# Eleven instead of twelve blocks in the MLP's first product, and the attention's output projection as three rounded products

### Which function is being tuned?

```python
def _layer(x, wqkv, qs, ksc, wo, lg, lb, w1, b1, w2, b2):
    ...                                   # q, k: norms and rotary; HEADS = 8, DIM_HEAD = 64, INNER = 512
    o = local_attention(q, k, v)          # softmax over this window of 128 tokens and the one before
    o = o.transpose(0, 2, 1, 3).reshape(b, n, INNER)
    x = x + o @ wo                        # wo: 512 x 256
    h = shift_token(x)
    mu = h.mean(-1, keepdims=True)
    var = h.var(-1, keepdims=True)
    h = (h - mu) / jnp.sqrt(var + 1e-05) * lg + lb
    h = h @ w1 + b1                       # w1: 256 x 1364, HID = 682
    a, g = jnp.split(h, 2, axis=-1)
    h = a * jax.nn.gelu(g, approximate=False)
    x = x + h @ w2 + b2                   # w2: 682 x 256
    return x

s = _L0_attn_ref(xn, ...)
g = _silu(_L0_ffn_ref(xn, ...))           # two layers
x = x + s * g
```

### Which lines change?

The MLP's first product had six blocks of 128 hidden columns for the values and six for the gates, the last of each six holding 42 columns and zeros. Now the last block of the values and the last of the gates share one block: the values' 42 columns at 0, the gates' 42 columns at 64. ScalarE and VectorE read and write half of the partitions there. The bias `b2` becomes one more row of `w2`, against a row of ones in `hid`, and GpSimd's addition of it (`x1b`) is gone.

`weigh` now scales the values' bank in place. ScalarE rounds the bank to the high half of `oT` (`oh`), VectorE subtracts it for the low half (`low_out`), and `out_projection` makes three rounded products per block. `wo` is cut into halves once per layer, in iterations 1 and 33. In both orders of VectorE `low_out` stands between `knorm` (in even iterations `gate_read` too) and the low half of the turned queries.

```diff
 HIDP = HC * P
 TAIL = HID - (HC - 1) * P
+TAIL_ROW = P // 2
+GATE0 = HC
+W1_BLOCKS = 2 * HC - 1
...
         wqkv_s, wqkv_in = sb_halves("wqkv_s", [P, 2, DC, 3 * E])
-        wo_s = sb("wo_s", [P, E // P, D])
-        w1_s = sb("w1_s", [P, DC, 2 * HIDP])
+        wo_s, wo_in = sb_halves("wo_s", [P, 2, E // P, D])
+        w1_s = sb("w1_s", [P, DC, W1_BLOCKS * P])
         w2_s = sb("w2_s", [P, HC, D])
-        b2_s = sb("b2_s", [P, D])
...
         row_inv = sb("row_inv", [P, H])
         pT = sb("pT", [P, len(STEP_HEADS), 4, P])
-        oT = sb("oT", [P, HP, P])
+        oT = sb("oT", [P, 2, HP, P])
         row_invT = sb("row_invT", [P, HP, P])
         x1 = sb("x1", [P, 2, D])
         x1_shift = sb("x1_shift", [P, 2, P])
-        x1b = sb("x1b", [P, 2, D])
...
             def load_wo(l):
-                sp.dma_start(wo_s[:, :, :], wo[l].rearrange("(c p) n -> p c n", p=P)).then_inc(wo_loaded, 16)
+                sp.dma_start(wo_in[:, 1, :, :], wo[l].rearrange("(c p) n -> p c n", p=P)).then_inc(wo_loaded, 16)
             def load_w1(l):
-                w1_v = w1[l].rearrange("(c p) (a n) -> p c a n", p=P, a=2)
-                w1_t = w1_s[:, :, :].rearrange("p c (a n) -> p c a n", a=2)
-                for a in range(2):
-                    sp.dma_start(w1_t[:, :, a, 0:HID], w1_v[:, :, a, :]).then_inc(w1_loaded, 16)
+                w1_v = w1[l].rearrange("(c p) n -> p c n", p=P)
+                full, tail_at = (HC - 1) * P, (HC - 1) * P + TAIL_ROW
+                sp.dma_start(w1_s[:, :, 0:HID], w1_v[:, :, 0:HID]).then_inc(w1_loaded, 16)
+                sp.dma_start(w1_s[:, :, GATE0 * P:GATE0 * P + full], w1_v[:, :, HID:HID + full]).then_inc(w1_loaded, 16)
+                sp.dma_start(w1_s[:, :, tail_at:tail_at + TAIL], w1_v[:, :, HID + full:2 * HID]).then_inc(w1_loaded, 16)
             def load_w2(l):
                 sp.dma_start(w2_s[:, 0:HC - 1, :],
                              w2[l][0:(HC - 1) * P, :].rearrange("(m p) n -> p m n", p=P)).then_inc(w2_loaded, 16)
                 sp.dma_start(w2_s[0:TAIL, HC - 1, :], w2[l][(HC - 1) * P:HID, :]).then_inc(w2_loaded, 16)
-
-            def load_b2(l):
-                sp.dma_start(b2_s[:, :], everywhere(b2[l])).then_inc(b2_loaded, 16)
+                sp.dma_start(w2_s[TAIL_ROW:TAIL_ROW + 1, HC - 1, :], b2[l].unsqueeze(0)).then_inc(w2_loaded, 16)
...
             pool.memset(v_loc[:, :, :], 0.0).then_inc(setup_pool, 1)
             pool.memset(k_prev[0:1, :], 0.0).then_inc(setup_pool, 1)
+            pool.wait_ge(pads_zeroed, PADS)
+            pool.wait_ge(setup_pool, POOL_SETUP - 1)
+            pool.memset(hid[TAIL_ROW:P, HC - 1, :], 1.0).then_inc(setup_pool, 1)
             pool.wait_ge(setup_pool, POOL_SETUP)
...
                     root(inv_norm[:, proj.parity, 0:H], sq_clip[:, 0:H], H).then_inc(proj_pool.done("invq"), 1)
-                if att_u is not None:
-                    if window(att_u).low == 0:
-                        pool.wait_ge(b2_loaded, 16 * (layer(att_u) + 1))
-                    pool.wait_ge(att_dve.sem, att_dve.at("x1", att_u))
-                    pool.tensor_tensor(x1b[:, att_u.parity, :], x1[:, att_u.parity, :], b2_s[:, :],
-                                       ALU.add).then_inc(att_pool.done("x1b"), 1)
                 if i.low == UNITS:
...
                 copy(halved(wqkv_s[:, 0, :, cols]), wqkv_in[:, 1, :, cols]).then_inc(setup_act.done(f"{name}_{l}"), 1)
+            def cut_wo(l):
+                act.wait_ge(wo_loaded, 16 * (l + 1))
+                copy(halved(wo_s[:, 0, :, :]), wo_in[:, 1, :, :]).then_inc(setup_act.done(f"wo_{l}"), 1)
+
             def exps(step, a):
...
                 bias = b1_cols(layer(m))
                 act.wait_ge(mlp_pe.sem, mlp_pe.at("ga", m))
-                for j in range(4, HC):
-                    ins = act.activation(gel[:, j, :], mlp_bank[0][:, (j - 4) * P:(j - 3) * P], ACT.Gelu,
-                                         bias=bias[:, HC + j:HC + j + 1])
-                ins.then_inc(mlp_act.done("ga"), 1)
+                act.activation(gel[:, HC - 2, :], mlp_bank[0][:, 0:P], ACT.Gelu, bias=bias[:, 2 * HC - 2:2 * HC - 1])
+                act.activation(gel[0:TAIL_ROW, HC - 1, :], mlp_bank[0][TAIL_ROW:P, P:2 * P], ACT.Gelu,
+                               bias=bias[TAIL_ROW:P, 2 * HC - 1:2 * HC]).then_inc(mlp_act.done("ga"), 1)
...
                         act.wait_ge(att_pe.sem, att_pe.at("pv", a))
                     copy(v_loc[:, proj.parity, :], proj_bank[:, :]).then_inc(proj_act.done("v"), 1)
+                if a is not None:
+                    act.wait_ge(att_dve.sem, att_dve.at("o", a))
+                    copy(halved(oT[:, 0, :, :]), att_bank[1][:, :].rearrange("p (g i) -> p g i", g=HP))\
+                        .then_inc(att_act.done("oh"), 1)
                 if m is not None:
...
                 dve.wait_ge(att_act.sem, att_act.at("inv", a))
                 dve.wait_ge(att_pe.sem, att_pe.at("pv", a))
-                dve.tensor_tensor(oT[:, :, :], att_bank[1][:, :].rearrange("p (g i) -> p g i", g=HP),
-                                  row_invT[:, :, :], ALU.mult).then_inc(att_dve.done("o"), 1)
+                values = att_bank[1][:, :].rearrange("p (g i) -> p g i", g=HP)
+                dve.tensor_tensor(values, values, row_invT[:, :, :], ALU.mult).then_inc(att_dve.done("o"), 1)
+
+            def low_out(a):
+
+                dve.wait_ge(att_act.sem, att_act.at("oh", a))
+                dve.tensor_tensor(halved(oT[:, 1, :, :]), att_bank[1][:, :].rearrange("p (g i) -> p g i", g=HP),
+                                  oT[:, 0, :, :], ALU.subtract).then_inc(att_dve.done("ol"), 1)
...
                 bias = b1_cols(layer(m))
                 dve.wait_ge(mlp_act.sem, mlp_act.at("ga", m))
-                for j in range(4, HC):
-                    ins = dve.scalar_tensor_tensor(hid[:, j, :], mlp_bank[0][:, (j - 2) * P:(j - 1) * P],
-                                                   bias[:, j:j + 1], gel[:, j, :], ALU.add, ALU.mult)
-                ins.then_inc(mlp_dve.done("ga"), 1)
+                dve.scalar_tensor_tensor(hid[:, HC - 2, :], mlp_bank[0][:, 2 * P:3 * P],
+                                         bias[:, HC - 2:HC - 1], gel[:, HC - 2, :], ALU.add, ALU.mult)
+                dve.scalar_tensor_tensor(hid[0:TAIL_ROW, HC - 1, :], mlp_bank[0][0:TAIL_ROW, P:2 * P],
+                                         bias[0:TAIL_ROW, HC - 1:HC], gel[0:TAIL_ROW, HC - 1, :], ALU.add, ALU.mult)\
+                   .then_inc(mlp_dve.done("ga"), 1)
...
                                   ALU.subtract).then_inc(setup_dve.done(f"{name}_{l}"), 1)
+            def cut_wo(l):
+                dve.wait_ge(setup_act.sem, setup_act.at(f"wo_{l}", ONCE))
+                dve.tensor_tensor(halved(wo_s[:, 1, :, :]), wo_in[:, 1, :, :], wo_s[:, 0, :, :], ALU.subtract)\
+                   .then_inc(setup_dve.done(f"wo_{l}"), 1)
+
             def low_turned(u, name, done, halves, b):
...
                 if a is not None:
                     scores("a0", a, att_bank[0])
+                if i.low in WO_CUT:
+                    cut_wo(WO_CUT[i.low])
                 if y is not None:
...
                 if two is not None:
                     gate_read(two)
+                if a is not None:
+                    low_out(a)
                 if m is not None and one is None and i.low != UNITS:
...
                 if m is not None:
                     dve.wait_ge(mlp_pe.sem, mlp_pe.at("w2", m))
-                    dve.wait_ge(att_pool.sem, att_pool.at("x1b", m))
                     if layer(m) == 1:
                         dve.wait_ge(x2_stored, 16 * NW)
                     elif m.back(1).exists():
                         dve.wait_ge(x2_stored, 16 * m.number())
-                    dve.tensor_tensor(x2[:, :], mlp_bank[1][:, 0:D], x1b[:, m.parity, :], ALU.add)\
+                    dve.tensor_tensor(x2[:, :], mlp_bank[1][:, 0:D], x1[:, m.parity, :], ALU.add)\
                        .then_inc(mlp_dve.done("x2"), 1)
...
             def out_projection(a, b):
                 if window(a).low == 0:
-                    pe.wait_ge(wo_loaded, 16 * (layer(a) + 1))
-                pe.wait_ge(att_dve.sem, att_dve.at("o", a))
+                    pe.wait_ge(setup_dve.sem, setup_dve.at(f"wo_{layer(a)}", ONCE))
+                pe.wait_ge(att_dve.sem, att_dve.at("ol", a))
                 for g in range(HP):
-                    ins = mm(b[:, 0:D], oT[:, g, :], wo_s[:, g, :], g == 0, g == HP - 1)
+                    ins = mm3(b[:, 0:D], oT[:, :, g, :], wo_s[:, :, g, :], g == 0, g == HP - 1)
                 ins.then_inc(att_pe.done("wo"), 1)
...
                 if m is not None:
                     pe.wait_ge(mlp_act.sem, mlp_act.at("g0", m))
-                    hidden(m, mlp_bank[0], 0, HC + 4, 2)
+                    hidden(m, mlp_bank[0], 0, GATE0 + 4, 1)
+                    hidden(m, mlp_bank[0], 1, HC - 1, 1)
                 if i.low == 0:
...
```

(30 more changed lines are left out.)

### What did one profiled run look like?

How to read it: one execution, slowest core, us unless ns; L and a number is a source line. 1 busy time by engine, 2 the same in 40 slices (tenths; PEclk the granted TensorE clock), 3 DMA queues, 4 the chain that set the end, 5 groups by cost and what they waited for, 6 DMA issues and landing times.

```text
span 1949.9 us, 48022 instructions
## 1 busy us (share of the span) xinstructions
PE 1912.5 (98%) x15178; PEld 1666.7 (85%) x15178; DVE 1530.1 (78%) x4570; ACT 1198.4 (61%) x2796; POOL 1014.5 (52%) x1004
## 2 busy tenths in 40 slices
PE   5899999999999999999999999999999999999998
PEld 3788888888888888888888888888888888888887
DVE  5787787887777877877877778878788787788785
ACT  3565656666656656656666566566566566566564
POOL 2555545645545545455455455464555554564552
PEclk8999999999999999999999999999999999999999
DMA  5010000010000110000221111110111110111100
GB/s 202 20 34 27 25 27 26 25 32 20 30 25 23 31 30 22 27 27 25 66 64 54 34 34 42 35 34 28 43 32 43 35 32 30 40 35 42 36 27 28
DMA packets 81151, 72.75 MB, mean 37 GB/s; under 512 B 13484, under 2 KB 74344, under 8 KB 81096
## 3 DMA queue, kind: packets, MB, share of 16 engines
q1 hardware_dynamic: 81096, 72.05, 12.0%
HBM read 42.64 MB, written 16.78 MB: 30 GB/s over the span
## 4 chain that ended last, share of the span: by engine, by line
PE 92%; DVE 3%; ACT 2%; issue 1%; DMA 1%; SPq 0%; POOL 0%; DVEq 0%; POOLq 0%; ACTq 0%
PE bank L1469 51%; PE bank L1474 23%; PE bank L1481 14%; PE bank L1516 5%; DMA k_prev<-k_carry 1%; DVE mix_work L1082 1%; DVE mix_work L1081 1%; POOL k_carry L722 0%; ACT xT L792 0%; DVE wqkv_s L1195 0%; ACT rot L895 0%; ACT prob L817 0%; ACT wqkv_s L792 0%; DVE x L1445 0%; DVE prob L1023 0%
## 5 line engine op out<-in xcount | busy, mean ns | idle before, releaser
L1469 PE MATMUL bank<-hT_n,w_s 128*128 128x128 f32 x3072 | 384.3, 278 | 0.9 <-ACT hT_n L890 0.9
L1469 PEld LDWEIGHTS bank<-hT_n,w_s 128*128 128x128 f32 x3072 | 361.4, 192 | 20.6 <-issue 10.6
L817 ACT ACTIVATE prob<-prob,row_min 128x256 f32<-128x256 f32 x512 | 257.4, 508 | 170.8 <-DVE row_min L1023 170.6
L1474 PE MATMUL bank<-wqkv_s,xT 128*128 128x512 f32 x1152 | 320.2, 414 | 4.6 <-DVE wqkv_s L1195 1.8
L1474 PEld LDWEIGHTS bank<-wqkv_s,xT 128*128 128x128 f32 x1152 | 207.5, 191 | 54.5 <-DVE wqkv_s L1195 3.7
L662 POOL TENSOR_TENSOR inv_norm<-sq_clip,half_neg 128x8 f32<-128x8 f32 x128 | 233.8, 1827 | 7.7 <-DVE sq_clip L1268 7.6
L712 POOL TENSOR_TENSOR rot_other<-raw,rot_t 128x256 f32<-128x256 f32 x256 | 184.2, 751 | 92.8 <-ACT raw L792 92.8
L1023 DVE CUSTOM_DVE_ANT_0 prob<-bank,table,inv_norm 128x256 f32<-128x256 f32 x512 | 226.4, 479 | 5.2 <-issue 4.0
L1469 PE MATMUL bank<-w_s,hid 128*128 128x256 f32 x768 | 199.9, 384 | 0.0
L1481 PE MATMUL bank<-table,prob 128*128 128x128 f32 x1280 | 183.8, 274 | 1.5 <-ACT pT L792 1.2
L1481 PEld LDWEIGHTS bank<-table,prob 128*128 128x128 f32 x1280 | 149.5, 143 | 7.5 <-ACT pT L792 1.9
(11 more groups left out here) (177 smaller groups left out, 4113.2 us busy)
## 6 DMA issues: line engine op xcount, KB each, us to landing
k_prev<-k_carry SPq DMA_DIRECT2D x32, 224.0 KB, 2.5
x_s<-in_L_attn_x SPq DMA_DIRECT2D x32, 128.0 KB, 2.1
rot_s<-in_rotary SPq DMA_DIRECT2D x64, 64.0 KB, 2.0
rows_normalised<-xh SPq DMA_DIRECT2D x32, 128.0 KB, 1.7
y_n<-rows_normalised SPq DMA_DIRECT2D x32, 128.0 KB, 2.1
x_between_layers<-x SPq DMA_DIRECT2D x32, 128.0 KB, 1.7
s_between_passes<-s_out SPq DMA_DIRECT2D x32, 128.0 KB, 1.7
x_s<-x_between_layers SPq DMA_DIRECT2D x32, 128.0 KB, 2.0
```

What stands on the lines that cost most here:

```text
L817: ins = act.activation(prob[:, h, :], prob[:, h, :], ACT.Exp, bias=row_min[:, h:h + 1], scale=-1.0, accum_out=row_sum[:, h:h + 1])
L1469: return pe.matmul(out, lhsT, rhs, start=first, stop=last)
L1474: ins = pe.matmul(out, halved(left[:, a]), halved(right[:, b]), start=first and n == 0, stop=last and n == 2)
```

### How long did it take before?

| | before |
|---|---|
| time, median of 3 runs | 1949.07 us (1945.32 to 1951.06) |
| the profiled execution: its own time, its span | 1951.69 us, 1949.9 us |
| TensorE (PE) busy, share of the span | 1912.5 us, 98% |
| VectorE (DVE) busy | 1530.1 us, 78% |
| ScalarE (ACT) busy | 1198.4 us, 61% |
| GpSimd (POOL) busy | 1014.5 us, 52% |
| chain that ended last, by engine | PE 92%, DVE 3%, ACT 2% |
| granted TensorE clock, mean | 0.996 |

### Faster or slower?

Change in run time: +1.4%.

| | before | after |
|---|---|---|
| time, median (range) | 1950.07 us (1945.32 to 1952.01), 4 runs | 1976.03 us (1972.57 to 1977.94), 4 runs |
| ratio to before, 95% interval | | 1.0135 (1.011 to 1.016) |
| the profiled execution: its own time, its span | 1951.69 us, 1949.9 us | 1972.57 us, 1970.8 us |
| TensorE busy | 1912.5 us, 98% | 1882.5 us, 96% |
| VectorE, ScalarE, GpSimd busy | 1530.1, 1198.4, 1014.5 us | 1571.4, 1241.5, 966.4 us |

The kernel is 26 us slower: 1.35%, clear of the interval. TensorE has 30 us less work under way and the span is 20.9 us longer in the profiled execution, so its idle time went up by 51 us. The rows say where. This is the group of the output projection's products on the page of the kernel before and then on that of the changed kernel (columns: busy us, mean ns of one instruction, then the idle time just before and what ended it).

A forecast was written before the change was run, and what follows sets the result against it. TensorE, busy 98% of the span, was taken to bound the kernel. From 1949 us, minus 28.5 for blocks, minus 11 for the projection, plus 46 for odd-iteration waits gave 1955.5, rounded to 1955 us, range 1936 to 1971.

The forecast's parts named there:

- Slower was the likeliest side: Whole kernel: slower by over 0.3% had chance 0.50, within 0.3% 0.22, faster by over 0.3% 0.28.
- A block less in each of 64 units: MLP's first product on TensorE: one of twelve blocks removed per unit, 0.45 us each, 28.5 us saved over 64.
- The projection takes 1.56 us instead of 1.73: Output projection on TensorE: twelve rounded products of 256 columns at 0.13 us, 0.17 us less each time, 11 us over 64.
- Even iterations don't wait: TensorE before the projection, even iterations: it has other work during the copy and subtraction, so no wait expected.
- Odd iterations wait 1.45 us: TensorE before the projection: waits for VectorE's subtraction, 1.7 us worked out, 1.45 taken, 46 us added over 32 odd iterations.
- The rest: Everything else, including GpSimd's addition gone and the two cuts of `wo`: put at nothing.
- The rival: Output projection: products at 0.11 us save 26 us, a 1.1 us wait costs 35, giving 1929 us; chance of faster 0.28.

### Why was the prediction right in its mechanism and too low in its sum?

The main cause of the measured outcome: in each of 32 odd iterations TensorE waits for the low half of the values, because VectorE makes it behind four gated products and the keys' normalisation. The changed kernel has 50.0 us of idle time before the output projection, all ended by that subtraction and 47.7 of it in the odd iterations; the kernel before had 0.9 us. This mechanism was forecast. What failed is the sum: it took one iteration's wait, made shorter, for all 32, and put everything at the start, at the change of layer and at the end at nothing. With the subtraction moved directly behind the scaling, and nothing else changed, the kernel took 1945.7 instead of 1976.0 us; with TensorE making two other products in the wait, 1944.9 us.

Point by point:

- *Slower was the likeliest side (0.50), at 1955 us.* The side was right. The measured 1976.03 us lies 21 us over the number and 5 us over the top of the range, 1971.
- *A block less in each of 64 units saves 28.5 us.* Right: with the eleven blocks alone the kernel took 1922.4 us, a ratio of 0.9861, 27 us less. In the changed kernel half of it is swallowed: with the block put back where it stood a steady pair of iterations took 0.42 to 0.44 us more and not 0.9, and the kernel 11 us more and not 28.5, since in odd iterations the block only shortens the wait. The sum had this in it, as the wait was reckoned from TensorE's earlier arrival.
- *The projection takes 1.56 us instead of 1.73, 11 us over all.* Nearly: it takes 1.52 us in odd and 1.66 us in even iterations (start to the start of the next group), 0.21 and 0.07 us less, 9 us over 32 pairs. TensorE's clock page in the Trainium skill ("TensorE: Matmul & The Clock Gate", section "Wait — 56ns, not 53.3ns?") gives back-to-back products at the full clock N / 2.4 GHz plus 2.5 ns, which makes 12 products of 256 columns an estimated 1.31 us; the trace has 1.52, so the measurement decides: 127 ns for a product and not 109.
- *Even iterations don't wait.* Right for all but the last, 64: the subtraction ends 0.43 us before TensorE starts the projection. In the last iteration TensorE waits 2.23 us, 0.86 in the kernel before.
- *Odd iterations wait 1.45 us, 46 us over all.* This term was too small. The profile's idle time is 1.53 us in the steady part of layer 0 and 1.26 in layer 1, and to either come 0.16 us, by which the transposes' modelled ends run past the time at which the next group could have started. That is 1.69 and 1.42 us, 50 us over 32 iterations. I took off 0.25 us from the wait that I had worked out in the one iteration that I had read, the 33rd, because its scaling started late; but the late start is the rule up to there: in all 17 odd iterations from 1 to 33 VectorE waits about 1.8 us or more ahead of the scaling, for the transfer that brings `k_prev`. Together with the projection's 9 us for 11 this accounts for what the steady pairs took over the sum, 9.5 us in 25 of them where it has 5.1.
- *The rest, the two cuts of `wo` among it, is put at nothing.* This is the step that failed most. In the steady parts a pair of iterations went from 59.19 to 59.69 us in layer 0 and to 59.44 us in layer 1: 9.5 us over the 25 pairs that I compared, out of 20.9 in the profiled execution. The six iterations around the change of layer (from the start of the projection in iteration 29 to that in 35) took 188.15 instead of 179.90 us, 8.3 us more where the steady rate gives 1.5. The trace shows three things there. First, the cut of `wo` holds VectorE for 2.55 us until ScalarE's half is done. ScalarE makes it behind two exponentials, and only 0.33 us of that is its own wait for the transfer of the weights. TensorE then waits 1.12, 0.20 and 0.54 us for what VectorE does late; the kernel before has none of these three waits:

```profile
1008.30 1.23 DVE L1209 TENSOR_TENSOR wo_s<-wo_s_in,wo_s 128x1024 fp32r<-128x1024 f32 x1 [2.55 <-ACT wo_s L785]
1009.44 0.54 DVE L1308 TENSOR_SCALAR y_n<-bank,mv_y,small_y 128x256 f32<-128x256 f32 x1
```

```profile
1010.04 1.66 PE L1491 MATMUL bank<-wk_s,xhT 128*128 128x512 f32 x6 [1.12 <-DVE y_n L1308]
...
1013.30 0.44 PE L1498 MATMUL bank<-table,h_n 128*128 128x128 f32 x2 [0.20 <-DVE h_n L1271]
...
1014.72 1.66 PE L1491 MATMUL bank<-win_s,xhT 128*128 128x512 f32 x6 [0.54 <-DVE mix_work L1328]
```

  Second, the waits at the projection are deeper there, 2.18 and 1.98 us. Third, the granted clock falls, as the last section shows; that is worth about 2.5 us. No run takes the cuts away alone. But the kernel in which TensorE fills the wait keeps them, and its mean granted clock in these six iterations is 1.00, where the changed kernel has 0.98. They took 182.52 us, 6.4 over its own steady pairs; the changed kernel is 9.5 over its own and the kernel before 2.4. So about 4 of the 7 us stay when the projection's wait is filled (1.7 us of them are waits for the gated products, ahead of the two products that fill it), and about 3 go.

  The other 3.1 us lie at the start (1.4) and at the end (1.8), and the 1.4 hides more. The first product with `wq_s` starts 4.2 us earlier in the changed kernel's profiled execution than in that of the kernel before:

```profile
45.88 1.67 PE L1474 MATMUL bank<-wq_s,xhT 128*128 128x512 f32 x6
```

```profile
41.67 1.67 PE L1491 MATMUL bank<-wq_s,xhT 128*128 128x512 f32 x6
```

  The change does not account for that: with TensorE filling the wait it starts at 46.21 us, with the block put back at 45.74, with the subtraction moved at 42.11, and up to there these kernels do the same. From that product on to the projection of iteration 7 the changed kernel took 5.6 us more; there the waits at the projection are 1.71, 1.92 and 2.11 us, and the clock falls behind the first and the third. So freed of the early start the profiles differ by 25.1 us: 9.5 in the steady pairs, 5.6 ahead of them, 8.3 at the change of layer and 1.8 at the end. The sum has 6.5 us, of which 5.1 are for the 25 pairs and 1.4 for all the rest, which measured 15.7.
- *The rival, 1929 us, with products at 0.11 us and a wait of 1.1 us.* Neither held: 0.127 and 1.4 to 1.7 us.

The profiled execution of the changed kernel is its fastest of four (1972.6; the others 1974.5 to 1977.9 us). The kernel before was timed again beside every experiment, and its times lie in two groups, 1945.3 to 1946.6 and 1949.1 to 1953.0 us; its profiled execution, at 1951.7, is in the upper one. That fits a start that is early in some executions and late in others, and the 25.1 us fit the 26 of the medians; but the others have no trace, so it is not shown.

The rounded projection did not pay in any order that was tried. With the better orders it still cost 1945 - 1922.4 = 23 us against the plain one. In the order with the subtraction directly behind the scaling, 20.6 us of idle time stay before the projection, more than the 9 us that the shorter products give. Against the kernel with the plain projection its profiled execution is 23.7 us longer: 9.9 us of that in the 25 steady pairs, 7.5 in the six iterations around the change of layer and 5.4 ahead of the projection of iteration 7, so more than half stands at the edges.

### What carries over to other kernels?

Where one engine is busy all the time, a cheaper form of an operation that needs one more hand-over between other engines is reckoned by the time at which its last input is ready, not by its work: look up what stands between the old input and the new one in each engine's order, in every variant of the iteration. A saving that stands before such a wait, on the same engine, is lost in it, so two changes that are each good on paper may have to be priced together. And a term for edges (start, change of layer, end) belongs in the sum when the steady wait gets deeper there, or when a change adds an operation there for which one engine must wait for another: here the edges made more than half of the profile's difference. Before two single profiles are subtracted, their starts should be laid side by side: here one execution was 4.2 us ahead before the loop was well under way.

### What did the runs show of the hardware?

A wait of TensorE may cost more than its length. In the profiled execution of the changed kernel the granted clock fell to half, 1.2 GHz, behind the deepest waits: at 61 us behind 1.83 and 1.71 us of idle time, at 183 us behind 0.50 and 2.11, at 962 us behind 0.76 and 2.18, and in the last iteration, at 1948 us, behind 2.23. The first of these is only in part the change's, as the kernel before has a fall there too (0.74 granted from 64 to 68 us, behind 1.83). Stretches of 4 us around the fall at 962 us (columns: stretch, its length, busy time of TensorE's products and weight loads, VectorE, ScalarE, GpSimd, then the granted clock, DMA share and GB/s):

```profile
960.00:964.00 4.00, 1.82 (x10) 1.58 (x11) 3.82 (x10) 2.79 (x6) 2.55 (x3) 0.72 0.60 176
964.00:968.00 4.00, 4.00 (x16) 3.37 (x15) 0.50 (x2) 0.00 (x0) 0.77 (x1) 0.50 0.58 234
968.00:972.00 4.00, 4.00 (x50) 3.18 (x50) 2.74 (x7) 1.74 (x4) 0.00 (x0) 0.93 0.01 2
```

The products in it, from the timeline:

```profile
962.75 2.93 PE L1491 MATMUL bank<-wo_s,oT 128*128 128x256 f32 x12 [2.18 <-DVE oT L1045]
965.48 1.91 PE L1486 MATMUL bank<-w_s,hid 128*128 128x256 f32 x4
967.18 1.06 PE L1498 MATMUL bank<-table,rot 128*128 128x128 f32 x4
```

The projection took 2.73 us there instead of 1.52 and the two groups behind it 1.70 and 0.99 us instead of 0.86 and 0.53, so the fall cost 2.5 us, more than the wait of 2.18 us that it followed. The steady waits of 1.53 us, once in 60 us, left the clock at 1.00, and so did the waits of 1.92 us at 122 us and of 1.98 us at 1030 us. That an idle array is held at 1.2 GHz, and gets its full clock back by activity, is also what the Trainium skill says ("TensorE: Matmul & The Clock Gate", section "What's actually happening"); the trace agrees, with 0.50 granted from 964 to 968 us, under products without a gap that followed the idle time, and 0.93 in the 4 us behind.

Rounded products of 256 columns with new weights for each came every 127 ns in odd iterations, and plain float32 instructions of the same width every 216 ns (1.73 us for eight). Three rounded products for two plain instructions save 12% there, not a half, and 4% in even iterations (1.66 us for twelve).
